# A three-layer graph attention network with a residual norm: the last layer's GpSimd norms in two halves, and another order of VectorE's work

## The diff under test

In the steps of the last layer that both add the mix and add the input, GpSimd inverts the first norm's four columns, signals, and then inverts the second norm's four; ScalarE's first norm waits for the first half alone. On VectorE low halves 3 and 4 (low(2) and low(3) in the code) stand before and after the second half of the mix's addition, the first norm's statistics and aggregation come directly behind them, and the second half of the second norm's statistics and its aggregation come behind low half 5 (low(4)). The rest of the program is as before.

```diff
@@ -645,6 +646,27 @@
                                    moments[:, :, :, 0].rearrange("p i b -> p (i b)"), scratch, minus_half[:, :],
                                    norm_step, 4 * e)
 
+            def scales_apart(e):
+
+                n = e - LAST - 3
+                pool.wait_ge(moments1_done, G * e + G)
+                hold(pool, z1_done, G * e)
+                columns_inverted(0, 6 * n)
+                pool.wait_ge(moments2_done, G * (e - 3) + G + 1)
+                hold(pool, z2_done, G * (e - 3) + 1)
+                columns_inverted(1, 6 * n + 3)
+
+            def columns_inverted(norm, first):
+
+                four = slice(norm * G, norm * G + G)
+                var, rstd, nmean, shift = (scratch[:, i, four] for i in range(4))
+                pool.tensor_scalar(var, moments[:, norm, :, 1], EPS, None, ALU.add).then_inc(part_step, 1)
+                pool.tensor_scalar(nmean, moments[:, norm, :, 0], -1.0, None, ALU.mult).then_inc(part_step, 1)
+                pool.wait_ge(part_step, first + 2)
+                pool.tensor_tensor(rstd, var, minus_half[:, four], ALU.pow).then_inc(part_step, 1)
+                pool.wait_ge(part_step, first + 3)
+                pool.tensor_tensor(shift, nmean, rstd, ALU.mult).then_inc(norm_step, 2)
+
             def first_power(e):
 
                 pool.wait_ge(first_eps, 2 * e + 1)
@@ -753,7 +775,9 @@
                     scale_residual(t + 1)
                 if ahead and not add:
                     shift_residual(t + 1)
-                if mix or close:
+                if mix and add:
+                    scales_apart(t + 2)
+                elif mix or close:
                     scales(t + 2, mix, close)
                 if ahead and add:
                     if scores:
@@ -818,8 +842,8 @@
                     act.activation(dst(b), src(b), ACT.Identity, bias=scratch[:, 3, first + b:first + b + 1],
                                    scale=scratch[:, 1, first + b:first + b + 1]).then_inc(done, 1)
 
-            def normalise1(u):
-                act.wait_ge(norm_step, 4 * u + 4)
+            def normalise1(u, apart=False):
+                act.wait_ge(norm_step, 4 * u + (2 if apart else 4))
 
                 if isinstance(u, int) and u == 1:
                     act.wait_ge(zt_mm, 1)
@@ -933,7 +957,7 @@
                         if scores and c == 1:
                             x_high(t + 3)
                 if mix:
-                    normalise1(t + 2)
+                    normalise1(t + 2, apart=add)
                 if scores:
                     softmax_numerators(t + 3)
                 if ahead:
@@ -1326,23 +1350,34 @@
                 if close:
                     statistics2(t - 1, 0)
                 low(1)
-                if close:
+                apart = mix and add
+                if close and not apart:
                     statistics2(t - 1, 1)
                 if mix:
                     add_mix(t + 2, 0)
+                    if not apart:
+                        add_mix(t + 2, 1)
+                low(2)
+                if apart:
                     add_mix(t + 2, 1)
-                low(2)
+                    low(3)
                 if mix:
                     statistics1(t + 2, 0)
-                if close:
+                if close and not apart:
                     aggregate2(t - 1)
-                low(3)
+                if not apart:
+                    low(3)
                 if mix:
                     statistics1(t + 2, 1)
+                if apart:
+                    aggregate1(t + 2)
                 if before_last:
                     statistics3(t - 2, part=0)
                 low(4)
-                if mix:
+                if apart:
+                    statistics2(t - 1, 1)
+                    aggregate2(t - 1)
+                elif mix:
                     aggregate1(t + 2)
                 if before_last:
                     statistics3(t - 2, part=1)
```

More of the change, by code:

```diff
@@ L198, in gnn_layers_resnorm_kernel @@
         norm_step = sem("norm_step")
+        part_step = sem("part_step")
         z1_done = sem("z1_done")
```

## The computation

```python
for l in range(3):
    scores = (x @ wi[l])[:, :, None] + (x @ wj[l])[:, None, :] + attn_b[l]
    scores = where(scores >= 0, scores, 0.2 * scores)
    attn = softmax(where(mask, scores, -inf))
    h = layernorm(x + attn @ x, g1[l], beta1[l])
    x = layernorm(h + gelu(h @ W1[l] + b1[l]) @ W2[l] + b2[l], g2[l], beta2[l])
out = layernorm_without_gain(x_input + x)
```

## Baseline

| | |
|---|---|
| median of three runs | 1233.29 us (1232.47 to 1234.65) |
| the profiled execution | 1233.54 us, span 1231.8 us, mean granted clock 0.993 |
| TensorE matmul busy | 1187.8 us, 96% of the span |
| ScalarE busy | 1074.1 us, 87% |
| VectorE busy | 1057.4 us, 86% |
| GpSimd busy | 794.3 us, 64% |
| ScalarE's wait for the scales (L818 for L634), 945 to 1095 us | 9.4 us in 7 waits |
| TensorE's weight loads waiting for low halves (L1510 for L1153), 945 to 1095 us | 4.6 us in 10 waits |
| VectorE's masked scores waiting for the mask (L1031), 945 to 1095 us | 4.4 us in 6 waits |

### One profiled run, no edit

The page is one execution under the profiler, slowest core; times in us unless marked ns, Lnnn a source line. Parts: engine busy times, 40 slices in busy tenths (PEclk is TensorE's granted clock), DMA queues, the critical chain, the costliest instruction groups (busy, mean ns, idle before and its releaser), DMA issues.

```text
span 1231.8 us, 27395 instructions
## 1 busy us (share of the span) xinstructions
PE 1187.8 (96%) x7697; PEld 1081.7 (88%) x7697; DVE 1057.4 (86%) x2990; ACT 1074.1 (87%) x1917; POOL 794.3 (64%) x645
## 2 busy tenths in 40 slices
PE   2889999999999999999999999999999999999997
PEld 2679999999999998999999999998899888898896
DVE  7878888988888888888888888887899999999747
ACT  4769999999999989999999999998999988998863
POOL 3567777776645535654565355445578887888896
PEclk9989999999999999999999999999999999999999
DMA  6464342233222344222232122144323333333421
GB/s 207 160 207 144 129 150 82 94 96 104 74 69 68 104 146 148 95 82 87 86 100 72 69 71 68 52 138 138 104 87 103 113 98 115 103 100 109 134 87 52
DMA packets 120464, 130.72 MB, mean 106 GB/s; under 512 B 13992, under 2 KB 98636, under 8 KB 120396
## 3 DMA queue, kind: packets, MB, share of 16 engines
q1 hardware_dynamic: 118652, 127.55, 32.6%
q10 hardware_dynamic: 1744, 2.36, 0.6%
HBM read 83.51 MB, written 46.37 MB: 105 GB/s over the span
## 4 chain that ended last, share of the span: by engine, by line
PE 67%; DMA 9%; DVE 7%; issue 6%; POOL 5%; ACT 3%; SPq 3%; POOLq 0%; DVEq 0%; ACTq 0%
PE ps_hid L1510 20%; PE ps_mlp L1562 11%; PE ps_mlp L1558 11%; PE ps_mlp L1557 11%; PE ps_hid L1514 10%; DMA blocked<-masks 4%; PE ps_mix L1442 4%; DMA sj_parts<-sj_blocks 3%; POOL w_raw L668 2%; SPq L444 2%; PE ps_scores L1464 1%; POOL scratch L632 1%; DMA z_parts<-res 1%; DVE dot_junk L970 1%; DVE neg_scores L1031 1%
## 5 line engine op out<-in xcount | busy, mean ns | idle before, releaser
L1557 PE MATMUL ps_mlp<-w_hi,act_hi 128*128 128x256 f32 x1528 | 378.0, 285 | 0.0
L1558 PE MATMUL ps_mlp<-w_lo,act_hi 128*128 128x256 f32 x1528 | 374.7, 283 | 0.0
L1153 DVE TENSOR_TENSOR act_lo<-ps_hid,act_hi 128x512 fp32r<-128x512 f32 x384 | 262.8, 684 | 108.6 <-ACT act_hi L872 107.7
L869 ACT ACTIVATE ps_hid<-ps_hid,cols 128x512 f32<-128x512 f32 x384 | 253.8, 661 | 59.2 <-PE ps_hid L1514 43.5
L1558 PEld LDWEIGHTS ps_mlp<-w_lo,act_hi 128*128 128x128 f32 x1528 | 293.0, 192 | 1.8
L1557 PEld LDWEIGHTS ps_mlp<-w_hi,act_hi 128*128 128x128 f32 x1528 | 292.6, 191 | 1.8
L345 POOL TENSOR_TENSOR X<-X,g_rows 128x1024 f32 (+1 forms) x46 | 114.1, 2480 | 218.1 <-ACT X L818 218.1
L1510 PE MATMUL ps_hid<-ht_hi,w_hi 128*128 128x512 f32 x764 | 241.2, 397 | 10.1 <-DVE act_lo L1153 10.1
L872 ACT ACTIVATE act_hi<-ps_hid 128x512 fp32r<-128x512 f32 x384 | 230.0, 599 | 12.1
L1514 PE MATMUL ps_hid<-ht_lo,w_hi 128*128 128x512 f32 x764 | 237.7, 392 | 0.9 <-DVE ht_lo L1145 0.9
L1510 PE MATMUL ps_hid<-ht_hi,w_lo 128*128 128x512 f32 x764 | 237.9, 393 | 0.0
(11 more groups left out here) (112 smaller groups left out, 1906.6 us busy)
## 6 DMA issues: line engine op xcount, KB each, us to landing
z_parts<-res SPq DMA_DIRECT2D x47, 512.0 KB, 2.6
zt_raw<-z_parts SPq DMA_DIRECT2D x188, 128.0 KB, 2.8
sj_rows<-sj_parts SPq DMA_DIRECT2D x46, 256.0 KB, 5.3
blocked<-masks SPq DMA_DIRECT2D x32, 256.0 KB, 5.5
w_raw<-in_x_dram SPq DMA_DIRECT2D x16, 512.0 KB, 6.1
out_dram<-w_raw SPq DMA_DIRECT2D x15, 512.0 KB, 3.2
w_raw<-in_L_gnn_W_dram SPq DMA_DIRECT2D x4, 1024.0 KB, 8.5
X<-in_x_dram SPq DMA_DIRECT2D x4, 1024.0 KB, 7.3
```

The costliest lines, as they stand in the source:

```text
L869: act.activation(ps_hid[c % 3][:, :], ps_hid[c % 3][:, :], ACT.Gelu, bias=col(b1_cols, u, c)).then_inc(gelu_done, 1)
L1153: dve.tensor_tensor(act_lo[:, c, :], ps_hid[c % 3][:, :], act_hi[:, c, :].bitcast(F32), ALU.subtract).then_inc(act_lo_done, 1)
L1557: pe.matmul(dst, act_hi[:, c, tok], w2_hi[:, c, :], start=(c == 0), stop=False)
L1558: pe.matmul(dst, act_hi[:, c, tok], w2_lo[:, c, :], start=False, stop=False)
```

## Expected

The prediction took a loop of waits over the mask, not TensorE, to bound the last layer. Its sum was 0 in the loop and 0.3 to 1 us less in the drain: 1232.7 us, between 1229.6 and 1236.2.

## Measured

About level: a run takes 0.36% more time than it did.

The changed kernel takes 1237.59 us (median, 1236.73 to 1238.18) against 1232.98 us before in the same comparison: a ratio of 1.0036, with a 95% interval of 1.0026 to 1.0045. It is 4.6 us slower. The profiled execution took 1236.73 us, its span 1235.0 us, at a mean granted clock of 0.995 (0.993 before).

The account below looks back on a forecast made before the run.

Parts of the forecast that it names:

- The step that failed: VectorE's list: low halves 2 and 3 come 0.6 us sooner, low half 4 some 0.3 us later, before TensorE's eighth product.
- A second step: Last layer: TensorE is not the limit; a loop of waits without a matmul is, a turn of about 25 us.
- the loop over the mask: Masked scores, leaky minimum, GpSimd's residual shift and third norm, store of y, queued loads, mask, next masked scores; about 25 us.
- What held: GpSimd's scales before the leaky minimum: 2.3 us more, within 2.8 of waiting; first norm about 0.3 us sooner, buying nothing in the loop.
- The one gain in the sum: After the last mask, the chain through scales and ScalarE: 0.3 to 1 us less in the drain.
- The strongest rival named: Each GpSimd half takes 2.8 us, leaky minimum reached 0.5 us late in some nine turns: 1237.8 us; slower overall 0.19.

## Review

### Why the prediction was wrong

The prediction was 1232.7 us, no change, with a range of 1229.6 to 1236.2 us; 1237.59 us were measured.

**The main cause of the outcome** is VectorE's new order. With that order alone, and GpSimd as before, the kernel took 1237.57 us against 1232.48 us, all of the loss; with GpSimd's halves alone it took 1233.43 us against the same 1232.48, a ratio of 1.0005 (0.9996 to 1.0014). In the new order the whole of the first norm's statistics and its aggregation, 1.8 us, stand between the fourth low half and the fifth. TensorE's eighth product writes the PSUM tile that the fifth low half reads, and it starts 0.06 us after that half's end. TensorE's weight loads wait 0.9 us for it in each of eleven steps, and a step goes from TensorE's own 24.3 us to 25.2.

**The step that failed** is that on VectorE. The prediction said that the third and fourth low halves (its numbers 2 and 3, counted from 0) come 0.6 us sooner and the fifth (its number 4) some 0.3 us later, "which takes most of TensorE's gain back", and put nothing into the sum. In a step that no wait for the mask had delayed, counted from the step's first matmul of the mix, the third came 0.1 us sooner, the fourth 0.2, and the fifth 1.0 us later. It had ended 0.4 us ahead of the eighth product before, so it is now late, and TensorE's weight loads wait 0.9 us a step. There was no gain to be taken back either: in such a step TensorE had waited for no low half. The third can't come sooner than ScalarE's high half for it: VectorE now stands idle 1.27 us there, and what it used to do in that time stands behind. The prediction's figures are nearly those of a step that a late mask had already delayed (that of 981.22 us in the kernel before, against 983.00 in the changed one: the third starts 0.6 us sooner, the fifth 0.4 later), where VectorE's list starts some 0.5 us later against TensorE. Where they were read is not on record.

**A second step was too strong**: that TensorE is not the limit in the last layer, so that a delay on its path is hidden by the loop over the mask. That loop set the pace only from the fourth of the eleven steps on. In the first three, TensorE was busy through the whole of its own 24.3 us, and there the 0.9 us came through whole, 0.8 to 0.9 a step. In the other eight a step took 24.9 us on average before, and 25.2 after: over 0.2 us a step. Together that is 272.3 us against 276.8 us for the eleven steps, 4.5 us, where the medians differ by 4.6. A path that has 0.6 us of room is not a path that a change can load with 0.9.

**What held**: GpSimd's halves take more time and still reach the leaky minimum early. The prediction put 2.3 us more against 2.8 us of waiting; the halves took 1.5 us more, and the wait fell to 1.4 us. The first norm's scales were forecast 0.3 us sooner; with the halves alone ScalarE waited 1.1 us for them (9.6 us in 9 waits, 870 to 1165 us) against 1.2 before (12.4 us in 10). That changed nothing in the time, as forecast.

**The one gain in the sum did not come.** The prediction took 0.3 to 1 us off behind the last mask, because ScalarE gets the first norm's scales sooner there. From the end of the eleven steps to the end of the span the changed kernel took 75.8 us against 76.0. Where TensorE's loss is mended or absent, that part grew instead: 77.1 us with the halves alone, 77.6 us with the change and both of VectorE's deadlines met. There VectorE waits 1.1 and 1.9 us for GpSimd's last scales. The prediction had looked for a cost of the halves only at the leaky minimum; in the changed kernel itself this wait does not occur.

**The strongest rival named** came out at 1237.8 us, next to the measured 1237.59, and yet it was the wrong one. It had GpSimd 0.5 us late for the leaky minimum in nine turns. GpSimd came 1.4 us early there, and with its halves alone the kernel is not slower beyond the noise. That the time is right is luck, and no evidence for the mechanism.

**Two deadlines, not one.** My first account after the result, the late fifth low half alone, was also too small. With that half put ahead of the second half of the statistics the kernel took 1238.89 us: the wait at the eighth product was gone, and one of the same 0.9 us stood at the second matrix, which waits for the eighth low half at the end of the same list. With only the list shortened by 0.7 us (a part of the second norm's statistics back in the idle time) it took 1237.26 us, and the first wait stayed. Both edits together gave 1233.64 us (against 1231.54 us for the kernel before beside it), and the eleven steps took 272.0 us, as before the change (272.3).

The Trainium skill says in "PSUM — Partial Sum Buffer", section "Engine vs sequencer instructions", that the queues of ScalarE, VectorE and GpSimd are strictly first in, first out. The trace agrees: VectorE idled 1.27 us before the third low half while statistics whose input was ready stood behind it, and used half of that time once they were put ahead.

The Trainium skill says in "Perfetto Trace Analysis", section "Optimization Strategy", that the same gap repeating on the engine that should be saturated can mean that there is not enough SBUF or PSUM for the next tile. The gap here fits the form, 0.9 us in each of eleven steps at a product that waits for its PSUM tile. But with the same three tiles and two of VectorE's operations moved it was gone, so here it was the order of the list. Whether a further tile would have hidden it too, no run here shows.

### What to carry to other kernels

When operations on a helper engine are reordered, list every deadline that another engine sets for that list, and the earliest time at which each entry can start; an operation moved from ahead of an entry that has to wait to behind it delays everything after it by the idle time that opens. A second chain that now ends last hides only as much as it is longer: compare the two paths' lengths step by step, the early steps too, before a delay is called free. Removing one missed deadline and seeing no gain does not clear it, since the next one may be missed by the same amount. Read the room before a deadline from a step that nothing else has delayed.

### What the runs showed of the hardware that was not expected

GpSimd's inversion shrinks far less than its columns: eight columns took 2.6 us, four took 2.1 us start to start, and the power alone 1.67 us against 1.04 us. Splitting such a small operation buys little lead for the first half, over 2.0 us after its start: 0.6 us here, at a price of 1.5 us for both.
